# Attention and mixture of experts in one kernel: slot list ahead of the first unit's later maxima, query and key products pushed back, joined diagonal steps, last projection split by heads

**Trace summary.** One profiled execution on the slowest core, in us unless ns is written; L12 is line 12 of the kernel. 1 busy time (PEld: TensorE's weight loads), 2 busy tenths in 40 slices (PEclk: granted clock), 3 DMA queues, 4 the chain that ended last, 5 costly groups with the idle time before them and its releaser, 6 DMA issues.

```text
span 464.8 us, 8495 instructions
## 1 busy us (share of the span) xinstructions
PE 429.5 (92%) x2851; PEld 253.5 (55%) x2851; DVE 313.4 (67%) x1007; ACT 243.8 (52%) x607; POOL 196.3 (42%) x239
## 2 busy tenths in 40 slices
PE   7999969479989999999999979999999999999985
PEld 7585423133563465556575656566564665557434
DVE  4917797998987847756747555765767665672593
ACT  1564355026438646644645536655566554655862
POOL 5411225141353375456843554246633654324211
PEclk9999979968999999999999999999999999999999
DMA  8089884236392269353944388144955444400691
GB/s 277 13 211 261 240 219 135 69 118 246 66 190 77 80 161 252 97 176 104 253 169 148 102 212 243 37 147 135 249 153 168 115 171 132 128 21 21 203 298 45
DMA packets 40374, 71.35 MB, mean 154 GB/s; under 512 B 5893, under 2 KB 30598, under 8 KB 40332
## 3 DMA queue, kind: packets, MB, share of 16 engines
q0 software_dynamic: 9360, 39.99, 26.9%
q1 hardware_dynamic: 27996, 27.54, 24.3%
q10 hardware_dynamic: 2976, 3.29, 2.2%
HBM read 55.85 MB, written 15.60 MB: 154 GB/s over the span
## 4 chain that ended last, share of the span: by engine, by line
PE 74%; DVE 7%; DMA 6%; ACT 5%; issue 4%; POOL 2%; SPq 1%; another core or an unknown queue 0%; ACTq 0%; POOLq 0%
PE psum L1247 14%; PE psum L1290 14%; PE psum L1228 13%; PE psum L1209 12%; PE psum L1299 8%; PE psum L1140 4%; DMA qk_parts<-stage 3%; ACT probs L848 3%; PE psum L1273 3%; DVE psum L949 2%; PE psum L1164 2%; PE psum L1280 2%; DMA x<-in_x 2%; DVE mxa L952 2%; PE psum L1255 1%
## 5 line engine op out<-in xcount | busy, mean ns | idle before, releaser
L848 ACT ACTIVATE probs<-psum 128x512 f32<-128x512 f32 (+3 forms) x384 | 158.6, 508 | 60.8 <-PE psum L1228 54.8
L949 DVE CUSTOM_DVE_ANT_0 psum<-psum,maskrow 128x128 f32<-128x128 f32 (+3 forms) x256 | 122.2, 505 | 30.7 <-PE psum L1209 27.5
L1228 PE MATMUL psum<-packq,packk 99*128 99x512 bf16 (+3 forms) x384 | 98.3, 335 | 4.7 <-ACT probs L848 3.1
L1209 PE MATMUL psum<-packk,packq 96*128 96x512 bf16 (+3 forms) x384 | 96.5, 334 | 4.4 <-ACT probs L848 1.6
L952 DVE TENSOR_REDUCE mxa<-psum 128x1 f32<-128x512 f32 x128 | 87.8, 686 | 11.6 <-PE psum L1209 11.2
L1247 PE MATMUL psum<-probs,v 128*32 128x512 f32 (+3 forms) x768 | 77.5, 495 | 3.9 <-POOL probs L786 3.2
L786 POOL TENSOR_SCALAR_AFFINE_SELECT probs<-probs 128x512 f32<-128x512 f32 x64 | 41.2, 647 | 78.1 <-ACT probs L848 76.2
L1209 PEld LDWEIGHTS psum<-packk,packq 96*128 96x128 bf16 x384 | 35.5, 99 | 55.4 <-issue 18.6
L1228 PEld LDWEIGHTS psum<-packq,packk 99*128 99x128 bf16 x384 | 35.0, 98 | 52.2 <-issue 18.0
L760 POOL DMA_INDIRECT xg<-xn_rows,token x39 | 37.7, 967 | 34.4 <-PE psum L1280 27.3
L1107 DVE SCALAR_TENSOR_TENSOR tanh<-tanh,psum 128x256 f32<-128x256 f32 x39 | 16.4, 420 | 49.9 <-ACT tanh L876 40.8
(11 more groups left out here) (121 smaller groups left out, 470.2 us busy)
## 6 DMA issues: line engine op xcount, KB each, us to landing
qk_parts<-stage SPq DMA_DIRECT2D x24, 256.0 KB, 3.2
stage<-expert_rows SPq DMA_DIRECT2D x16, 256.0 KB, 4.0
packq<-qk_parts SPq DMA_DIRECT2D x16, 192.0 KB
packk<-qk_parts SPq DMA_DIRECT2D x16, 192.0 KB
x<-in_x SPq DMA_DIRECT2D x4, 512.0 KB, 8.6
packq<-qk_parts SPq DMA_DIRECT2D x16, 128.0 KB
packk<-qk_parts SPq DMA_DIRECT2D x16, 128.0 KB
xn_rows<-probs ACTq DMA_DIRECT2D x4, 512.0 KB, 12.9
```

The costliest lines, as they stand in the source:

```text
L848: act.activation(probs[:, g % RING, h, 0:width], psum[:, bank, 0:width], ACT.Exp, scale=SCALE)\
L949: ins = dve.tensor_tensor_reduce(out=chunk, in0=chunk, in1=maskrow[:, BANK - width:], scale=1.0, scalar=NEG, op0=ALU.add, op1=ALU.max, acc ...
L1209: pe.matmul(psum[:, bank, 0:width], packq[0:MAXROW, u % SLOTS, i // HALF, h, P * (i % HALF):P * (i % HALF + 1)], packk[0:MAXROW, u % SLOTS ...
L1228: pe.matmul(psum[:, bank, 0:width], packk[0:KROWS, u % SLOTS, j // HALF, h, P * (j % HALF):P * (j % HALF + 1)], packq[0:KROWS, u % SLOTS, ...
```

**Starting point.**

| what | value |
|---|---|
| time before, median of 3 (lowest to highest) | 471.8 us (470.96 to 472.11) |
| the profiled execution's own time, and its span | 466.59 us, 464.8 us |
| TensorE busy | 429.5 us (92%) |
| VectorE busy | 313.4 us (67%) |
| ScalarE busy | 243.8 us (52%) |
| GpSimd busy | 196.3 us (42%) |
| DMA | 71.35 MB, mean 154 GB/s |

**Reference program.**

```python
def _L0_attn_ref(x, Wq, bq, Wk, bk, Wv, bv, Wo, bo):
    q = jnp.einsum('btc,hcd->bhtd', x, Wq) + bq[None, :, None, :]
    k = jnp.einsum('btc,hcd->bhtd', x, Wk) + bk[None, :, None, :]
    v = jnp.einsum('btc,hcd->bhtd', x, Wv) + bv[None, :, None, :]
    scores = jnp.einsum('bhtd,bhsd->bhts', q, k) * scale
    probs = jax.nn.softmax(scores + causal, axis=-1)
    y = jnp.einsum('bhts,bhsd->bhtd', probs, v)
    y = y.transpose(0, 2, 1, 3).reshape(Bn, Tn, H * D)
    return y @ Wo + bo

def _L0_ffn_ref(hidden_states, Wr, Wg, Wu, Wd):
    router_logits = jnp.einsum('bsh,he->bse', hidden_states, Wr)
    topk_logits, selected = jax.lax.top_k(router_logits, TOP_K)
    router_probs = jax.nn.softmax(topk_logits, axis=-1)
    for e in range(NUM_EXPERTS):
        w_e = jnp.where(selected == e, router_probs, 0.0).sum(axis=-1, keepdims=True)
        g = jnp.clip(jax.nn.silu(hidden_states @ Wg[e]), -LIMIT, LIMIT)
        out = out + ((g * (hidden_states @ Wu[e])) @ Wd[e]) * w_e

xn = _layernorm(x, axis=-1)
x = x + _L0_attn_ref(xn, ...) + _L0_ffn_ref(xn, ...)
```

**Patch.** The routing's top-2, list and experts stages get dues from 20000 on in place of 60000, ahead of unit 0's maxima of its second half (30000 on). The query and key products after the first four get dues 10000 later. The experts' pace goes from 120 to 390 us to 90 to 375 us, and natural scores take 0.6 in place of 0.75 of the unit before, the last unit's 10 us sooner. The last two key blocks of each half (256 and 128 queries wide) become one step with one exponential of 384 columns for each head and one mask for both blocks. For the last 8 token tiles the projection is split: heads 0 to 7 are projected and added to the residual after the second of the last four units, heads 8 to 15 at the end, where those of the first four of these tiles are due 40 us later.

```diff
-STEPS = [(c, j) for c in range(T // BANK) for j in range((c + 1) * BANK // P)]
+STEPS = [(c, js) for c in range(T // BANK)
+         for js in [*((j,) for j in range((c + 1) * BANK // P - 2)), ((c + 1) * BANK // P - 2, (c + 1) * BANK // P - 1)]]
 NS = len(STEPS)
...
-LATE = NT - 4
+LATE = NT - TB
...
+def step_blocks(n):
+
+    c, js = STEPS[n]
+    blocks, at = [], 0
+    for j in js:
+        t0 = max(P * j - BANK * c, 0)
+        blocks.append((j, t0, BANK - t0, at))
+        at += BANK - t0
+    return blocks
...
-SPREAD = 0.75
+SPREAD = 0.6
+LAST_DUE = 40000
...
-PACE = dict(attention=(60000, 425000), experts=(120000, 390000))
+PACE = dict(attention=(60000, 425000), experts=(90000, 375000))
...
+        ahead = 10000 * (u == UNITS - 1)
+        begin, end = due_at[NS * (u - 1)] - ahead, due_at[NS * u] - ahead
         return begin + (end - begin) * SPREAD * sum(nat_weight[:m]) / sum(nat_weight)
...
-        due = 10 * n + 6 + op if k < 4 else 15000 + 1500 * (k - 4)
+        due = 10 * n + 6 + op if k < 4 else 25000 + 1500 * (k - 4)
...
-    dve(("top",), 1200, [("ACT", ("v", NT - 1))], 60000)
-    dve(("topi",), 2300, [("DVE", ("top",))], 60001)
-    job("ACT", ("gates",), 216, [("DVE", ("topi",))], 60001)
-    dve(("hot",), 1000, [("DVE", ("topi",))], 60002)
+    dve(("top",), 1200, [("ACT", ("v", NT - 1))], 20000)
+    dve(("topi",), 2300, [("DVE", ("top",))], 20001)
+    job("ACT", ("gates",), 216, [("DVE", ("topi",))], 20001)
+    dve(("hot",), 1000, [("DVE", ("topi",))], 20002)
     pe(("route",), 1400, [("DVE", ("hot",))], 100, takes=("route",), mode="b")
-    dve(("place",), 3700, [("PE", ("route",))], 60003, frees=("route",))
+    dve(("place",), 3700, [("PE", ("route",))], 20003, frees=("route",))
     for k in range(2):
-        dve(("rows", k), 2300, [("DVE", ("place",))], 60004)
-        dve(("tiles", k), 2950, [("DVE", ("place",))], 60004)
+        dve(("rows", k), 2300, [("DVE", ("place",))], 20004)
+        dve(("tiles", k), 2950, [("DVE", ("place",))], 20004)
     pe(("list",), 2600, [("DVE", ("rows", 1)), ("DVE", ("tiles", 1))], 100, takes=("list",), mode="b")
-    dve(("experts",), 1600, [("DVE", ("tiles", 1))], 60005)
-    dve(("list",), 1300, [("PE", ("list",))], 60006, frees=("list",))
+    dve(("experts",), 1600, [("DVE", ("tiles", 1))], 20005)
+    dve(("list",), 1300, [("PE", ("list",))], 20006, frees=("list",))
...
+            tiles = range(TB * (u // G) + HALF * c, TB * (u // G) + HALF * (c + 1))
+            if u == G + G // 2 - 1:
+                for t in tiles:
+                    pdue = due + 5000 * (t % HALF) + 5000
+                    pe(("half_t", t), 110, [("DVE", ("norm", u, c))], pdue, ("half_t", t))
+                    after = [("PE", ("half_t", t))] + ([("PE", ("half", t - 2))] if t >= LATE + 2 else [])
+                    job("ACT", ("half_yt", t), 200, after, pdue, frees=("half_t", t))
+                    pe(("half", t), 427, [("ACT", ("half_yt", t))], pdue, ("half", t))
+                    dve(("half", t), 335, [("PE", ("half", t)), ("POOL", ("residual", t))], pdue, ("half", t))
             if u % G == G - 1:
-                for t in range(TB * (u // G) + HALF * c, TB * (u // G) + HALF * (c + 1)):
-                    pdue = due + 4000 * (t % HALF) if t < LATE else due
-                    pe(("proj_t", t), 220, [("DVE", ("norm", u, c))], pdue, ("proj_t", t))
+                for t in tiles:
+                    pdue = due + 4000 * (t % HALF) if t < LATE else due + LAST_DUE * (1 - c)
+                    pe(("proj_t", t), 220 if t < LATE else 110, [("DVE", ("norm", u, c))], pdue, ("proj_t", t))
                     after = [("PE", ("proj_t", t)), ("PE", ("proj", t - 2)) if t >= 2 else ("PE", ("bias",))]
-                    job("ACT", ("yt", t), 252, after, pdue, frees=("proj_t", t))
-                    pe(("proj", t), 853, [("ACT", ("yt", t))], pdue, ("proj", t))
+                    job("ACT", ("yt", t), 252 if t < LATE else 200, after, pdue, frees=("proj_t", t))
+                    pe(("proj", t), 853 if t < LATE else 427, [("ACT", ("yt", t))], pdue, ("proj", t))
...
-        after = [("SP", ("z_load", t)), ("DVE", ("proj", t)) if t < LATE else ("POOL", ("residual", t))]
+        after = [("SP", ("z_load", t)), ("DVE", ("proj" if t < LATE else "half", t))]
...
+                first, *rest = step_blocks(g % NS)
+                if rest:
+                    gap = rest[0][3] - first[3]
+                    cols = probs[:, g % RING, :, 0:2 * gap].rearrange("p h (a t) -> p h a t", t=gap)[:, :, :, 0:P]
+                    pattern = [[0, UH], [0, 2], [1, P]]
+                else:
+                    cols = probs[:, g % RING, :, 0:P]
+                    pattern = [[0, UH], [1, P]]
                 pool.affine_select(out=cols, in_=cols, compare_op=ALU.is_ge, fill=0.0, base=0,
-                                   pattern=[[0, UH], [1, P]], channel_multiplier=-1).then_inc(probs_masked, 1)
+                                   pattern=pattern, channel_multiplier=-1).then_inc(probs_masked, 1)
 
...
-                act.copy(yt[:, t % 2, :, :], psum[:, bank, 0:D].rearrange("p (a t) -> p a t", a=DC)).then_inc(freed[bank], 1)
+                c = 0 if t < LATE else DC - 1
+                act.copy(yt[:, t % 2, c:DC, :], psum[:, bank, P * c:D].rearrange("p (a t) -> p a t", t=P)).then_inc(freed[bank], 1)
+
+            def copy_yt_half(t):
+                bank = wait_filled(act, ("half_t", t))
+                if t >= LATE + 2:
+                    wait_filled(act, ("half", t - 2))
+                act.copy(yt_half[:, t % 2, :], psum[:, bank, 0:P]).then_inc(freed[bank], 1)
...
-                if t < LATE:
-                    wait_freed(dve, ("proj", t))
-                else:
-                    dve.wait_ge(residual_ready, t + 1)
...
+            def add_first_heads(t):
+                bank = wait_filled(dve, ("half", t))
+                dve.wait_ge(residual_ready, t + 1)
+                dve.tensor_tensor(x[:, t, :], psum[:, bank, 0:D], x[:, t, :], ALU.add).then_inc(freed[bank], 1)
...
+                for j, t0, width, at in step_blocks(n):
+                    ins = pe.matmul(psum[:, bank, at:at + width],
+                                    packk[0:KROWS, u % SLOTS, j // HALF, h, P * (j % HALF):P * (j % HALF + 1)],
+                                    packq[0:KROWS, u % SLOTS, c, h, t0:t0 + width], start=True, stop=True)
+                ins.then_inc(full, 1)
...
+                for j, t0, width, begin in step_blocks(n):
+                    for h in range(UH):
+                        at = VW * (UH * gr + h)
+                        ins = pe.matmul(psum[32 * h:32 * h + 32, bank, t0:BANK], v[:, TB * b + j, at:at + 32],
+                                        probs[:, g % RING, h, begin:begin + width], start=j == 0,
+                                        stop=last and j == js[-1], skip_group_check=True)
...
+                for c in range(DC) if t < LATE else (DC - 1,):
...
+            def transpose_first_heads(t):
+
+                if t % HALF == 0:
+                    wait_freed(pe, ("y_t", G + G // 2 - 1, t // HALF % 2))
+                bank, full = wait_room(pe, ("half_t", t))
+                pe.transpose(psum[:, bank, 0:P], y[:, t % TB, 0:P], ident[:, :]).then_inc(full, 1)
+
+            def project_first_heads(t):
+                wait_freed(pe, ("half_t", t))
+                bank, full = wait_room(pe, ("half", t))
+                pe.matmul(psum[:, bank, 0:D], yt_half[:, t % 2, :], wo[:, 0, :], start=True, stop=True).then_inc(full, 1)
...
+                chunks = range(DC) if t < LATE else (DC - 1,)
+                for c in chunks:
+                    ins = pe.matmul(psum[:, bank, 0:D], yt[:, t % 2, c, :], wo[:, c, :], start=c == chunks[0], stop=c == DC - 1)
...
```

More of the change, by code:

```diff
@@ L77, with step_width @@
 PAD = 4 * N
[L80 to L84, removed]
+def step_blocks(n):
[6 more added lines that the diff above has]
+    return blocks
+def step_width(n):
+    return sum(width for _, _, width, _ in step_blocks(n))
 def diagonal(n):
-    c, j = STEPS[n]
-    return P * j >= BANK * c
+    c, js = STEPS[n]
+    return P * js[0] >= BANK * c
 def last_of_half(n):
-    c, j = STEPS[n]
-    return j == (c + 1) * BANK // P - 1
+    c, js = STEPS[n]
+    return js[-1] == (c + 1) * BANK // P - 1
 DIAG = [sum(diagonal(m) for m in range(n)) for n in range(NS + 1)]
@@ L254, in make_plan @@
     m0, m1 = PACE["experts"]
-    weight = [step_span(n)[1] + 100 for n in range(NS)]
+    weight = [step_width(n) + 100 for n in range(NS)]
     due_at = [a0 + (a1 - a0) * (u * sum(weight) + sum(weight[:n])) / (UNITS * sum(weight))
@@ L262, in nat_due @@
             return 5000 if m < EARLY else 30000 + 400 * (m - EARLY)
-        begin, end = due_at[NS * (u - 1)], due_at[NS * u]
+        ahead = 10000 * (u == UNITS - 1)
+        begin, end = due_at[NS * (u - 1)] - ahead, due_at[NS * u] - ahead
         return begin + (end - begin) * SPREAD * sum(nat_weight[:m]) / sum(nat_weight)
```

(55 more changed lines are left out.)

**Forecast.** Outside opening and tail, TensorE's work and the holes in it bound the kernel. Savings of 8 (idle) + 4 (clock) + 2.3 (end) are 14.3 us, less about 0.5 for new waits, from 471.8: 458 us, range 449 to 467.

**Outcome.** The kernel now needs 2.7% less time.

| | before | after |
|---|---|---|
| median (lowest to highest) | 471.4 us (469.14 to 472.11) | 458.0 us (457.53 to 458.11) |
| ratio, 95% interval | | 0.9729, 0.9691 to 0.9767 |
| the profiled execution's time, its span | 466.59, 464.8 us | 458.00, 456.2 us |
| TensorE busy, and idle in the span | 429.5, 35.3 us | 425.2, 31.0 us |
| mean granted clock in the profiled execution | 0.978 | 0.992 |

The kernel became 13.4 us faster. The two traces are only 8.6 us apart: 4.3 us less idle and 4.3 us less busy TensorE for nearly the same work. The other 4.8 us are the distance between the profiled execution of the kernel before (466.59 us) and its median (471.4). On a second chip its executions took 467.93 us at a mean clock of 0.978 and up to 473.89 at 0.960 to 0.967; the profiled one, at 0.978, was one of the quick ones.

The account below looks back on a forecast made before the run.

Parts of the forecast that it names:

- TensorE's holes in 60 to 110 us can be filled by expert tiles if the list comes sooner: 60 to 110 us: list some 20 us earlier lets gathers, fetches and expert tiles fill 80 to 110 us; idle 11.9 us.
- 8 us of idle back: TensorE in 60 to 70 and 80 to 100 us: 8 of the 11.9 us of idle come back.
- 4 us of clock back: 60 to 110 us: matmuls partly at the lower clock would shrink 7.3 us at full clock; 4 of these come back.
- The pushed-back query and key products are filler: TensorE's early stretch: the query and key products pushed back also fill holes; no size of their own.
- 2.3 us off the end by the split projection: Kernel's end: half of 1.09 + 3.54 us moves to where TensorE waits for ScalarE and for the mask.
- Joined diagonal steps count only in the tail: Attention's diagonal steps: saved ScalarE time counts only in the tail, partly given back by a mask twice as wide; unsized.
- 0.5 us for new waits: Whole kernel: about 0.5 us taken off the 14.3 us sum of savings for new waits.
- The rival outcome, a fixed order that stalls on late expert rows: Late expert rows, or unit 0's later maxima over 20 us later, stall TensorE; about 477 us; chance of slower 0.08.

**Why the prediction was right, and which of its reasons were not.**

**Main cause.** The time fell from 471.4 to 458.0 us mainly because two changes of order, made together, fill TensorE better at 40 to 120 us: VectorE makes the list of slots before unit 0's later maxima, and the query and key products after the first four are pushed back. On the kernel before, the early list alone gave 470.5 us where neither gave 471.5, the later products alone gave 466.7, and both gave 460.2 (0.9783 of the time before, 0.9697 to 0.9870). That is 11.3 us; the whole change gave 13.4. The rest, 2.1 us by medians from different chips, is no more than what the split projection at the end was worth when it alone was undone. TensorE's idle time over 40 to 120 us was 15.7 us with neither and 9.2 with both, and the clock 0.87 and 0.96.

**"TensorE's holes in 60 to 110 us can be filled by expert tiles if the list comes sooner": right.** The list's matmuls moved from 94.7 to 67.3 us, 27 us where some 20 were forecast, and the first expert tile from 125.0 to 84.5. In 60 to 70 and 80 to 100 us, TensorE's idle fell from 11.9 to 3.9 us, the 8 us forecast. But that the list is what brings the gain was wrong as it stood: with the list's dues alone, its matmuls began 18.5 us sooner, at 76.2 us, and the kernel was no faster (470.5 us against 471.5).

**"8 us of idle back": right in those stretches, too large for the kernel.** Over 40 to 120 us only 3.6 us came back (15.7 to 12.1). New holes stood at 40 to 50 us, where TensorE waited 2.9 us for the negated maxima, and at 100 to 110 us. VectorE, which feeds TensorE there, was 76.8 us busy of those 80, which leaves little room; that no other order could close the holes is not shown.

**"4 us of clock back": right between the two traces, and the sum hit by luck.** In the traces TensorE's busy time fell by 4.3 us, and over 40 to 120 us the granted clock rose from 0.87 to 0.98. But with 8 us of idle, 4 of clock and 2.3 at the end, less 0.5, the forecast was 13.8 us, and the traces are only 8.6 us apart. The forecast took the 13.8 off the kernel before's median of then, 471.8 us, though its rows came from an execution of 466.59, and those 5.2 us made up for the shortfall of 5.2. Over 25 other executions of the kernel before, on two chips, the time rose by some 3.8 us for each 0.01 less of mean granted clock (an estimate, a straight line through them from 0.978 to 0.960). The profiled one stood at 0.978 and the medians of the two chips at 0.967 and 0.971, which would make 3 to 4 of the 4.8 us between it and the median of 471.4. So a large part of what was gained over the median may be clock that the kernel after keeps more steadily, as it stayed within 457.5 to 458.1 us at 0.985 to 0.992. That was not isolated.

**"The pushed-back query and key products are filler": this step missed.** The prediction took them as stuff to fill holes with and gave the gain to the list. Pushed back alone they gave 4.8 us, with the list still at 89 us. What the traces show in place of filling is unblocking. Early, the products' first parts waited 8.0 us in ScalarE for stores to free one of two staging buffers. Behind them VectorE stood for 2.7 us and the first exponential until 63.85 us, though its scores' matmuls had begun at 61.59, and TensorE waited 2.25 us for it. With the products later, the 8.0 us were 0.9, VectorE's waits for these parts came to 0.2, and the exponential ran at 60.91. The last product for v also ended at 40.5 in place of 45.5 us, and the router's top-2, the list's first stage, began at 42.1 in place of 46.95. The Trainium skill, in Perfetto Trace Analysis, section Tensor Engine Instruction, calls ScalarE, VectorE and GpSimd strict first-in, first-out engines; the trace agrees, as that exponential stood behind a 4.68 us wait for a DMA. That the list needs the later products rests on medians of one chip: it gave 6.5 us with them and 1.0 us, within the scatter, without; the surplus over the sum is only just clear of the intervals. With the list early alone, ScalarE still waited 6.2 us for stores in 40 to 80 us, and with both not at all. But that these waits are the reason was read from traces: no run gave the early products a third staging buffer, and v and the router also end 5 us sooner with the products later. With the list early alone, 2.9 us of idle were gained between 40 and 120 us and 3.8 lost before and behind, 2.7 of them between 120 and 200 us. Why that plan in particular lost them was not isolated.

**"2.3 us off the end by the split projection": the mechanism right, the row smaller.** The last transposes and projections took 2.92 us in place of 4.63, 1.7 us, not 2.3, as eight matmuls took 2.26 us where sixteen had taken 3.54, 0.28 us each in place of 0.22, both at full clock; why was not isolated. Yet with the split undone the kernel took 462.0 us, some 4 us more than the changed kernel, by intervals that overlap (0.9799, 0.9719 to 0.9879, against 0.9729, 0.9691 to 0.9767). Of the 3.3 us by which its end was longer, 1.6 go with a lower clock in that execution (0.57 over 454 to 456 us). The work moved off the end filled idle time, as forecast: TensorE's idle from 420 us on was 5.2 us with the split and 8.0 without, and its waits for masks there 1.0 and 3.2 us.

**"Joined diagonal steps count only in the tail": not settled.** With single steps the kernel took 461.1 us, but its idle from 420 us on was 5.1 us, no more than with joined ones, so the tail shows no gain. The masks for two blocks took 1.14 us against 0.71 for one, and a 384-column exponential 0.52 us against 0.40 + 0.29 for the separate ones. The forecast's 0.5 us for new waits was too small for what the masks alone show: TensorE waited 5.7 us for them over the whole changed kernel, 1.1 us with single steps and 3.2 in the kernel before. But with joined steps and the list late it was 1.9 us, so the wider mask by itself is not shown to be the reason. In all it was idle for 31.0 us with joined steps and 25.4 with single ones. What speaks for joined steps is busy time alone, 425.2 us against 434.7 for the same matmuls, at mean clocks of 0.992 and 0.981. Of that, 3.4 us lie in 40 to 120 us, at 0.98 against 0.91, and 1.5 before 40 us. The two traces with joined steps and both changes of order (the changed kernel, and it without the split) had 0.98 in 40 to 120 us; the three with single steps had 0.91, 0.91 and 0.96. Whether joined steps cause the better clock is open.

**The rival outcome, a fixed order that stalls on late expert rows: did not occur.** None of TensorE's waits of 0.2 us or more in the trace of the kernel after is put down to a gather or a fetch; in that of the kernel before, one of 1.7 us was for a gather. The faster pace of the experts, which might have mattered there, bought nothing that can be measured: all dues together took 0.9834 of the time before, list and products without the paces 0.9783, with overlapping intervals.

**What to carry to other kernels.**

A producer started too early may be no harmless filler: where it needed a buffer that a store had yet to empty, all that stood behind it in the order of its engine waited too, here up to 4.68 us. Before crediting a re-ordering to the hole that it visibly fills, run it alone and with its neighbour: here one was worth nothing measurable alone and 6.5 us after the other. Take the forecast's saving off the execution that its rows come from, and not off the median. And count idle over the whole stretch that the bounding engine covers, since a hole closed in one slice may open in the next.

**What the runs showed of the hardware that was not expected.**

The same program scatters with the granted clock: the kernel with the list late took 459.18 us at 0.984 and 465.84 at 0.971, and the kernel before 467.93 at 0.978 and 473.85 at 0.960. The changed kernel scattered by 0.6 us only in its four executions, where the kernel before, measured beside it, scattered by 3.0; why was not isolated. A comparison by one trace of each would have given 8.6 us for a change worth 13.4.
